# A recurrent layer, attention and a mixture of experts on eight cores: input projections in one go, attention products on VectorE

**Trace summary.** How to read it: one execution, slowest core, us unless ns; L and a number is a source line. 1 busy time by engine, 2 the same in 40 slices (tenths; PEclk the granted TensorE clock), 3 DMA queues, 4 the chain that set the end, 5 groups by cost and what they waited for, 6 DMA issues and landing times.

```text
span 153.3 us, 1835 instructions; the slowest of 8 cores (150.1 to 153.3 us)
## 1 busy us (share of the span) xinstructions
PE 120.1 (78%) x558; PEld 85.6 (56%) x558; DVE 101.8 (66%) x337; ACT 61.6 (40%) x135; POOL 58.0 (38%) x59
## 2 busy tenths in 40 slices
PE   0564999999999974737270499999999999999920
PEld 0312444444444634626150377999889889999920
DVE  2899990789989996768999779923223396003482
ACT  3015011910003148386511855556863157763300
POOL 6000006093000028280994099633755905440011
PEclk9996599999999999555555556999999999999995
DMA  4899999200000000000000000000000000200002
GB/s 69 211 309 312 336 345 325 124 0 0 0 0 4 0 0 2 0 0 0 2 0 0 0 0 4 0 0 0 2 4 0 0 2 4 68 0 0 0 0 68
DMA packets 4041, 8.41 MB, mean 55 GB/s; under 512 B 448, under 2 KB 1472, under 8 KB 3776
## 3 DMA queue, kind: packets, MB, share of 16 engines
q1 hardware_dynamic: 4032, 8.31, 17.6%
HBM read 7.78 MB, written 0.52 MB: 54 GB/s over the span
## 4 chain that ended last, share of the span: by engine, by line
PE 58%; DVE 17%; issue 9%; ACT 9%; POOL 2%; DMA 1%; POOLq 1%; DVEq 0%; ACTq 0%
PE sums L938 17%; PE rest L1040 12%; PE sums L1025 5%; PE rest L954 4%; PE sums L1026 4%; PE sums L1027 4%; DVE scores L574 3%; ACT xprev L804 2%; PE rest L991 2%; DVE prod L222 2%; PE rest L961 1%; DMA vecs<-vecs_dram 1%; DVE etmp L395 1%; DVE prod L232 1%; PE rest L978 1%
## 5 line engine op out<-in xcount | busy, mean ns | idle before, releaser
L1040 PEld LDWEIGHTS rest<-ew,xprev 128*128 128x128 f32 x240 | 29.0, 192 | 1.2
L1040 PE MATMUL rest<-ew,xprev 128*128 128x128 f32 x240 | 29.0, 275 | 0.0
L938 PE MATMUL sums<-xprev,tableT 128*128 128x512 f32 x56 | 27.3, 636 | 0.0
L288 POOL TENSOR_TENSOR rs<-var_eps,minus_half 128x4 f32<-128x4 f32 x10 | 10.1, 1011 | 43.3 <-DVE var_eps L539 43.3
L847 ACT ACTIVATE xprev<-sums 128x512 f32<-128x512 f32 x32 | 18.2, 608 | 12.2 <-PE sums L1027 11.8
L660 DVE SCALAR_TENSOR_TENSOR z<-rest,gates,z 128x128 f32<-128x128 f32 x28 | 8.0, 344 | 20.9 <-PE rest L1040 20.9
L938 PEld LDWEIGHTS sums<-xprev,tableT 128*128 128x128 f32 x56 | 11.2, 208 | 11.9 <-issue 11.9
L1025 PE MATMUL sums<-l_high,ew_low 128*128 128x512 f32 x32 | 14.9, 465 | 0.2 <-POOL l_low L320 0.2
L315 POOL TENSOR_TENSOR z<-z,post 128x512 f32<-128x512 f32 x8 | 10.1, 1269 | 10.5 <-ACT post L839 10.5
L1026 PE MATMUL sums<-l_low,ew_high 128*128 128x512 f32 x32 | 13.5, 422 | 0.0
L1027 PE MATMUL sums<-l_high,ew_high 128*128 128x512 f32 x32 | 13.4, 420 | 0.0
(11 more groups left out here) (163 smaller groups left out, 213.7 us busy)
## 6 DMA issues: line engine op xcount, KB each, us to landing
xprev<-xprev_dram SPq DMA_DIRECT2D x14, 256.0 KB, 9.2
ew<-ew_dram SPq DMA_DIRECT2D x2, 1024.0 KB, 14.8
xT<-xT_dram SPq DMA_DIRECT2D x2, 256.0 KB, 4.9
x_in<-x_dram SPq DMA_DIRECT2D x1, 512.0 KB, 10.4
out<-z SPq DMA_DIRECT2D x4, 128.0 KB, 1.8
mixw<-mixw_dram SPq DMA_DIRECT2D x1, 384.0 KB, 9.6
win<-win_dram SPq DMA_DIRECT2D x1, 192.0 KB, 8.6
attw<-attw_dram SPq DMA_DIRECT2D x1, 164.0 KB, 10.4
```

The source lines that it names most:

```text
L288: g.tensor_tensor(rs[:, n, half(q)], var[:, half(q)], minus_half[:], ALU.pow).then_inc(rstd_sem, 1)
L938: last = t.matmul(bank[q][part], tableT[:, j, part, :], xprev[:, q, j, :], start=(j == 0), stop=(j == NCH - 1))
L1040: last = t.matmul(moe_bank(q, e, n)[:, cols(n)], hT[:, q, e % 2, f, cols(n)], ew2[:, e, f, :], start=(f == 0), stop=(f == NF - 1))
```

**Timings so far.**

| what | value |
|---|---|
| median of 3 runs | 154.75 us (154.41 to 155.09) |
| the profiled execution, its own time | 155.12 us |
| its span on the slowest core | 153.3 us (cores 150.1 to 153.3) |
| busy: TensorE, VectorE, ScalarE, GpSimd | 120.1, 101.8, 61.6, 58.0 us |
| chain that ended last, by engine | TensorE 58%, VectorE 17%, ScalarE 9%, GpSimd 2%, issue 9% |
| TensorE busy, 28 to 44 us | 16.00 of 16.00 us, granted clock 1.00 |
| TensorE busy, 66 to 90 us | 10.58 of 24.00 us, granted clock 0.50 |
| VectorE busy, 66 to 84 us | 16.54 of 18.00 us |
| TensorE busy, 90 to 108 us | 18.00 of 18.00 us, granted clock 0.87 |

**Computes.**

```python
def _layernorm(x, axis=-1, eps=1e-05): ...

def _L0_ffn_ref(hidden_states, ...):      # S positions, B sequences, H = 128; 16 heads of 8, 4 of them for k and v
    ln1_out = _layernorm(hidden_states, ln1_weight, ln1_bias)
    qkv = jnp.einsum('sbh,oh->sbo', ln1_out, qkv_weight)
    ...
    scores = jnp.einsum('sbhd,tbhd->bhst', q, k) * scale
    scores = jnp.where(causal, scores, jnp.finfo(scores.dtype).min)
    probs = jax.nn.softmax(scores, axis=-1)
    attn = jnp.einsum('bhst,tbhd->sbhd', probs, v).reshape(S, B, H)
    hidden_after_attn = hidden_states + jnp.einsum('sbh,oh->sbo', attn, proj_weight)
    x = _layernorm(hidden_after_attn, ln2_weight, ln2_bias).reshape(-1, H)
    gate = jax.nn.softmax(jnp.einsum('th,eh->te', x, router_weight), axis=-1)
    top_probs, top_idx = jax.lax.top_k(gate, TOP_K)
    h_mid = jax.nn.gelu(jnp.einsum('th,ehf->etf', x, moe_w1))
    expert_out = jnp.einsum('etf,efh->eth', h_mid, moe_w2)
    ...
    return hidden_after_attn + moe_out

x = _layernorm(x + _L0_attn_ref(x, ...))     # the recurrence
x = _layernorm(x + _L0_ffn_ref(x, ...))
```

**Patch.** Four things are done. The fourth input projection (second half, second part) is issued with the other three, into a pair of banks that the first half does not use. All score and value products of the attention are VectorE's. The first half's input of the attention is normalised on VectorE, so that half needs no shift from GpSimd for it. The order of some work is changed: on VectorE the first half's residual comes ahead of the second half's score sums, and the router's top logit and gate of the first half come ahead of the value products of the second; on ScalarE the second half's transposed input is evacuated ahead of the first half's normalised residual input, and evac_l2 of the first half comes ahead of the second half's exp; on TensorE the transposes of the second half's xh2 and its routing come one expert later.

```diff
...
         qkv_ps, qkv_done = sem("qkv_ps"), sem("qkv_done")
         scores_done = sem("scores_done")
         qk_dve, pv_dve = sem("qk_dve"), sem("pv_dve")
-        qk_pool, shift_done, exp_done = sem("qk_pool"), sem("shift_done"), sem("exp_done")
-        probs_done, pv_pool, att_done = sem("probs_done"), sem("pv_pool"), sem("att_done")
+        shift_done, exp_done = sem("shift_done"), sem("exp_done")
+        probs_done, att_done = sem("probs_done"), sem("att_done")
         attT_ps, attT_done, proj_ps, h2_done = sem("attT_ps"), sem("attT_done"), sem("proj_ps"), sem("h2_done")
         varC, rstdC, xh2_done = sem("varC"), sem("rstdC"), sem("xh2_done")
         l2_ps, l2T_done, l2_high_done, l2_low_done = sem("l2_ps"), sem("l2T_done"), sem("l2_high_done"), sem("l2_low_done")
...
             return a.unsqueeze(1).to_broadcast([P, HALF, P])
-        u_bank = [(bank[1][2], bank[1][3]), (bank[0][3], bank[1][3])]
+        u_bank = [(bank[1][2], bank[1][3]), (bank[0][2], bank[0][3])]
         table_bank = [bank[1][0], bank[1][1]]
         bo, bo2 = derived[:, 0:1], derived[:, 1:2]
         qkv_w, proj_w, router_w = attw[:, 0:QKV], attw[:, QKV:QKV + D], attw[:, QKV + D:]
-        POOL_S = [(0, 1), (4, 5, 6)]
-        DVE_S = [(2, 3), (7,)]
         def qk_product(g, s):
...
                 pool.wait_ge(rstd_sem, q + 1)
                 g.tensor_tensor(shifts[:, n, half(q)], minus_mean[:, m, half(q)], rs[:, n_rs, half(q)], ALU.mult).then_inc(shift_sem, 1)
-            def qk_products(q):
-                pool.wait_ge(qkv_done, 4 * q + 4)
-                for s in POOL_S[q]:
-                    qk_product(g, s).then_inc(qk_pool, 1)
-
-            def pv_products(q):
-                pool.wait_ge(probs_done, q + 1)
-                for s in POOL_S[q]:
-                    pv_product(g, s).then_inc(pv_pool, 1)
-
             def sum_base(q):
                 pool.wait_ge(h2_done, q + 1)
                 pool.wait_ge(x1_done, q + 1)
...
             def rstd_xh(q):
                 rstd(varB, rstdB, 1, var_eps[:, 4, :], q)
-                shift(rstdB, shiftB, 2, 1, 1, q)
+                if q:
+                    shift(rstdB, shiftB, 2, 1, 1, q)
             def rstd_x1(q):
                 rstd(varB, rstdX, 2, var_eps[:, 1, :], q)
...
                 rstd_y(q)
                 rstd_xh(q)
                 rstd_x1(q)
-            qk_products(0)
-            pv_products(0)
-            qk_products(1)
             rstd_xh2(0)
             split_l2(0)
-            pv_products(1)
             sum_base(0)
             add_weighed(0, 0)
             add_weighed(0, 1)
...
             def normalise_tile(dst, src, m, n_rs, n):
                 return v.tensor_scalar(dst, src, moments[:, m, n, 0:1], rs[:, n_rs, n:n + 1], ALU.subtract, ALU.mult)
+            def normalise_xh():
+                dve.wait_ge(rstdB, 1)
+                for n in tiles(0):
+                    last = normalise_tile(xh[:, 0, cols(n)], z[:, n, :], 1, 1, n)
+                last.then_inc(xh_done, 1)
+
             def scores_products(q):
                 dve.wait_ge(qkv_done, 4 * q + 4)
-                for s in DVE_S[q]:
+                for s in tiles(q):
                     last = qk_product(v, s)
                 last.then_inc(qk_dve, 1)
...
                 return v.tensor_reduce(scores[:, s, 0:s + 1, :].rearrange("p t h -> p (t h)"),
                                        prod[:, ROW[s]:ROW[s + 1], :].rearrange("p t (h d) -> p (t h) d", d=HD), AX.X, ALU.add)
-            def scores_sums(q, n):
+            def scores_sums(q):
                 dve.wait_ge(qk_dve, q + 1)
-                scores_sum(DVE_S[q][n])
-
-            def scores_pool_sum(q, k):
-                dve.wait_ge(qk_pool, sum(map(len, POOL_S[:q])) + k + 1)
-                last = scores_sum(POOL_S[q][k])
-                if k == len(POOL_S[q]) - 1:
-                    last.then_inc(scores_done, 1)
+                for s in tiles(q):
+                    last = scores_sum(s)
+                last.then_inc(scores_done, 1)
             def scores_shift(q):
                 dve.wait_ge(scores_done, q + 1)
...
             def values_products(q):
                 dve.wait_ge(probs_done, q + 1)
-                for s in DVE_S[q]:
+                for s in tiles(q):
                     last = pv_product(v, s)
                 last.then_inc(pv_dve, 1)
             def values_sums(q):
                 dve.wait_ge(pv_dve, q + 1)
-                for s in (*DVE_S[q], *POOL_S[q]):
-                    if s in POOL_S[q]:
-                        dve.wait_ge(pv_pool, sum(map(len, POOL_S[:q])) + POOL_S[q].index(s) + 1)
+                for s in tiles(q):
                     last = v.tensor_reduce(att[:, q, cols(s)], values(s), AX.X, ALU.add)
                 last.then_inc(att_done, 1)
...
             split_ew1()
             enter(1)
             scan(1)
-            for q in range(2):
-                stats_y(q)
-                centre_y(q)
-                add_y(q)
-                stats_z(q)
+            stats_y(0)
+            centre_y(0)
+            add_y(0)
+            stats_z(0)
+            normalise_xh()
+            stats_y(1)
+            centre_y(1)
+            add_y(1)
+            stats_z(1)
             scores_products(0)
-            scores_sums(0, 0)
-            scores_sums(0, 1)
-            scores_pool_sum(0, 0)
-            scores_pool_sum(0, 1)
+            scores_sums(0)
             scores_shift(0)
             softmax(0)
             values_products(0)
             values_sums(0)
             scores_products(1)
-            scores_sums(1, 0)
-            scores_pool_sum(1, 0)
-            scores_pool_sum(1, 1)
             residual(0)
-            scores_pool_sum(1, 2)
+            scores_sums(1)
             scores_shift(1)
+            top_logit(0)
             softmax(1)
-            top_logit(0)
+            gate(0)
             values_products(1)
-            gate(0)
             values_sums(1)
             residual(1)
             accumulate(0, 4)
...
             def normalise(dst, src, n_rs, n_shift, n):
                 return a.activation(dst, src, ACT.Identity, bias=shifts[:, n_shift, n:n + 1], scale=rs[:, n_rs, n:n + 1])
-            def normalise_xh(q):
-                act.wait_ge(rstdB, q + 1)
-                act.wait_ge(shiftB, q + 1)
-                for n in tiles(q):
-                    last = normalise(xh[:, q, cols(n)], z[:, n, :], 1, 2, n)
+            def normalise_xh():
+                act.wait_ge(rstdB, 2)
+                act.wait_ge(shiftB, 1)
+                for n in tiles(1):
+                    last = normalise(xh[:, 1, cols(n)], z[:, n, :], 1, 2, n)
                 last.then_inc(xh_done, 1)
             def normalise_x1(q):
...
                 evac_out(q)
                 gelu_mixer(q)
             preload(2, ACT.Exp)
-            normalise_xh(0)
             evac_ln(0)
             evac_qkv(0)
-            normalise_xh(1)
-            normalise_x1(0)
+            normalise_xh()
             evac_ln(1)
             exp_scores(0)
+            normalise_x1(0)
             evac_qkv(1)
             normalise_x1(1)
             evac_att(0)
             normalise_xh2(0)
+            evac_l2(0)
             exp_scores(1)
-            evac_l2(0)
             exp_gates(0)
             preload(3, ACT.Gelu_apprx_tanh)
             gelu_expert(0, 0)
...
             weigh(0, 3)
             gelu_expert(0, 5)
             normalise_xh2(1)
+            gelu_expert(0, 6)
             evac_l2(1)
-            gelu_expert(0, 6)
             gelu_expert(0, 7)
             for e in range(NE):
                 gelu_expert(1, e)
...
             def project_in(q, part):
                 pe.wait_ge(win_loaded, 16)
                 pe.wait_ge(xT_loaded[q], 16)
-                if part and q:
-                    pe.wait_ge(rot_done, q)
                 t.matmul(u_bank[q][part], win[:, part, :], xT[:, q, :], start=True, stop=True).then_inc(u_ps, 1)
             def transpose_table(j):
...
             def mix_skip(q):
-                pe.wait_ge(rot_done, 1)
+                pe.wait_ge(rot_done, 2 - q)
                 pe.wait_ge(wrest_loaded, 16)
                 t.matmul(bank[q][2], win[:, 2, :], xT[:, q, :], start=True, stop=False)
...
             def mlp_in(q):
                 pe.wait_ge(outT_done, 2 * q + 1)
-                pe.wait_ge(rot_done, 2)
+                pe.wait_ge(rot_done, 2 - q)
                 t.matmul(bank[q][3], mixw[:, 2, :], outT[:, q, :], start=True, stop=True).then_inc(z_ps, 1)
...
             project_in(0, 0)
             project_in(0, 1)
             project_in(1, 0)
+            project_in(1, 1)
             pe.wait_ge(ident_ready, 1)
             transpose_table(0)
             transpose_table(1)
...
                 prefix(0, j)
                 if j + 2 < NCH:
                     transpose_table(j + 2)
-                if j == 4:
-                    project_in(1, 1)
             for j in range(NCH):
```

(6 more changed lines are left out.)

**Forecast.** The prediction took TensorE alone as the limit in the prefix sums and from the first expert on, with a chain across four engines between. It summed 0.86 + 0.6 + 0.55, about 2.0 us, to 152.7 us, range 150.9 to 154.7.

**Effect.** The change made the kernel slower by about half a per cent:

| | median, us | range, us | runs |
|---|---|---|---|
| before | 154.92 | 153.98 to 155.81 | 20 |
| changed | 156.03 | 154.76 to 167.13 | 20 |

A forecast was written before the change was run, and what follows sets the result against it.

The forecast's parts named there:

- The step that failed: Second half's attention: GpSimd's value products go to VectorE at 1.33 us for 1024 elements; att complete at about the same distance.
- The other side, as it was named: Value products: 2.94 us comes of strided output, not GpSimd; about 3 us more, TensorE waits, about 155.6 us; slower 0.15.
- The second half's score products: Second half's attention: three GpSimd score products go to VectorE, about 2.8 us, hidden by the first half's residual ahead.
- The fourth projection ahead of the tables: First term, prefix products: the projection falls into time in which TensorE waits; all that follows comes 0.86 us earlier.
- The first half's normalising on VectorE: Second term, first half's attention input: 1.66 us on ScalarE becomes 0.9 us for four tiles on VectorE; about 1.2 us off.
- The first half's products on VectorE: Third term, against the change: two sequences' products cost VectorE 0.5 us for scores, none to 0.2 us for values.
- Normalising and products together: Second and third terms, up to the first expert: about 0.6 us earlier, with the first term 1.5 us.
- The later place of the second transposes of xh2: TensorE, second half: transposing xh2 later removes a wait of 0.55 us.

**Why the prediction was wrong: value products were priced like score products.**

A time of 152.7 us was forecast, faster by 2.0 us; the kernel became slower by a ratio of 1.0056.

**The cause.** In the changed kernel att of the second half is complete 3.80 us later than before, counted from the transposes of the first half's att, and TensorE, which used to find it ready, waits 2.1 to 2.9 us for it on every core. The second half's value products, all on VectorE now, take 7.45 us (core 7); the forecast needed them to be short. The delay stands at the end of softmax already (3.65 us), and the value products, which written in rows pay it back, don't as they are. With these products for sequences 4, 5 and 6 put back on GpSimd alone, the kernel took 153.13 us and the wait was 0.61 us at most; with all of them on VectorE but written to consecutive elements, they took 3.82 us, there was no wait, and the kernel took 152.51 us.

**The step that failed.** The prediction priced the value products at the score product's rate, 1.33 us for 1024 elements (4.3 us for the second half's four), read the value product's 2.94 us as a collision with GpSimd, and so kept att in time. Both the stride and the collision are in those 2.94 us, and only one goes away with GpSimd's products: on VectorE the product of 1024 elements took 1.22 us in rows, 2.04 us transposed where GpSimd did not hold it up, and 2.94 us beside GpSimd's products. A value product writes with a step of as many elements as the sequence has terms (8 elements, 32 bytes, for the last one). Undisturbed, the four took 6.33 us transposed and 3.82 us in rows: 2.5 us are the step's. The other 1.1 us (7.45 - 6.33) are a collision again, with GpSimd's next sum, which had started 0.28 us ahead of the last product. The Trainium skill, "SBUF — State Buffer", section "Door 1: The DMA port swizzle", says that accesses which move to a new line of 16 bytes each time are penalised. The trace agrees: 419 and 415 ns at a step of 2 elements in place of 1, but 1062 against 683 ns at a step of 4. The same note has strides of up to four float32 values free. The trace does not bear that out, as a step of 3 already took 661 against 550 ns; here the measurement decides. The Trainium skill, "SBUF — State Buffer", section "Who interferes with whom", says that a VectorE instruction with two inputs in SBUF and a GpSimd one that reads SBUF contend, and that issue order decides which of them is blocked. The trace agrees, in both directions: a product of 3.15 in place of 2.04 us where the sum started 0.28 us ahead, a sum of 2.92 in place of 1.27 us where the product started 0.17 us ahead. With starts 0.07 us apart, the sum first, the sum was the one stretched (3.13 us), so recorded starts that close don't tell the order.

**The other side, as it was named.** That the 2.94 us came of the strided output was the prediction's strongest way to a slower kernel, with 155.6 us and 15%. Its mechanism came in part (the stride, and a collision beside it). Its time came close to the 155.8 us measured by luck: about 3 us more for the products, less the 2.3 us that att had to spare by the prediction itself, leave a wait of 0.7 us and some 153.4 us. The spare time was lost elsewhere: it was 1.3 to 1.6 us on seven of the eight cores, and the second half's scores used it up.

**The second half's score products.** They were to cost nothing: about 2.8 us more on VectorE (by the rate of 1.33 us it is 3.0 us), hidden by the first half's residual ahead of the score sums. The products took 2.6 us more (3.82 against 1.21 us for the one that VectorE had), and the residual was not delayed (VectorE still waited 0.23 us for its input). But all four score sums stand behind the residual now, where three stood ahead of it: they are done 2.61 us later, counted from the transposes of the first half's att (9.85 against 7.24 us), and softmax 3.65 us later (15.85 against 12.20 us), as the top logit, now ahead of softmax's sums, waits for the router. So this step failed too. It is the short value products that would have paid for it: in rows they and the gate took 5.84 us from softmax to the sums of the values, transposed 9.48 us, and 9.33 us before, when GpSimd made three of them.

**A time that fits by luck.** With the value products in rows, near the rate that the prediction gave them, the kernel took 152.51 us, and 152.7 us was forecast. The other terms don't bear that out: the projection was worth 0.95 us more than forecast, the first half 1.5 us less, and the score products were not free.

**The fourth projection ahead of the tables.** Right in direction, too small: 0.86 us were forecast, and the prefix products end 1.81 us earlier in the mean of the cores. Alone it made the kernel faster by 2.1 us (152.73 against 154.82 us; ratio 0.9831, interval 0.9780 to 0.9882). Beyond the projection's own time, TensorE's clock differed. Where it stood at 1.00 from 14 to 20 us, the prefix products took 26.00 us before (cores 1 and 4) and 25.14 us in the changed kernel (six cores), which is the projection's 0.86 us; at 0.72 they took 26.8 us in the changed kernel, at 0.52 they took 28.48 us before, with the projection among them. In the mean of the cores they took 27.17 and 25.56 us, so 0.75 us beyond the projection are the clock's, and 0.2 us an earlier start. On the slowest core of before, TensorE had stood idle for 3.06 us ahead of the tables and the granted clock of the next stretch (14 to 20 us) was 0.52, nearly all of it at 1.2 GHz; on core 3 of the changed kernel it had been idle for 1.70 us, and the clock was 1.00, which is 2.4 GHz. Six of eight cores before were below 1.00 in that stretch, two of eight after. The idle time alone doesn't decide it: in the changed kernel core 0 had been idle for 1.48 us and had 0.72, core 5 for 2.12 us and had 1.00.

**The first half's normalising on VectorE.** 1.2 us were forecast, 0.88 us measured: four tiles take 1.11 us and not 0.9 us, as the same operation did at the end of the kernel before (1.11 us from 150.04 us on, of which the prediction took the last two tiles' 0.51 us). That the second half's statistics, pushed back by it, would end before the scores need VectorE was wrong: q, k and v were ready at 61.90 us and the score products started at 63.31 us.

**The first half's products on VectorE.** 0.5 to 0.7 us were forecast against the change; the stretch from the transposes of xh to those of att grew by 1.76 us. The products themselves are some 0.9 us of it (1.69 for 1.17 us, 2.15 for 1.80 us); the exp, held up behind an evacuation, is another 0.9 us (VectorE idle for 1.35 us where it was 0.48 us). That the score products start 0.5 us later behind the transposes of xh is made up again, as their sums wait for GpSimd no more. Normalising and products together were to bring 0.6 us and cost 0.9 us, so the first expert started 1.02 us and not 1.5 us earlier.

**The later place of the second transposes of xh2.** The wait of 0.55 us went, as forecast. It shows as 0.3 us on seven cores; on core 3 the clock fell to half behind the wait for att (0.57 from 102 to 106 us), and the stretch behind took 1.2 us more than before (51.51 against 50.27 us).

Left open: what sets TensorE's clock ahead of the prefix products; how much of the wait would go if the top logit and the gate were put back behind softmax and the value products, which the trace prices at 1.1 and 2.0 us of VectorE; and whether the rest of the change without the value products is worth anything (153.13 us with it, 152.73 us with the projections first and nothing else; the intervals overlap).

**What to carry to other kernels.**

Before an elementwise product goes to another engine, price it by the same access pattern on that engine with nothing running beside it; an operation of the same shape with consecutive writes is not that price. When a duration has two possible reasons, a stride and a neighbour at the same port, and the change removes only one of them, the forecast has to hold for the other too. And a result that the critical engine used to find 1.5 us early in the mean of the cores (2.3 us on the slowest alone) has only that much to lose: 3.8 us more on the way to it became a wait of 2.4 us. So count everything that the change puts ahead of such a result, on every core, and not only the work that moved.

**What the runs showed of the hardware that was not expected.**

- Transposed writes of float32 on VectorE: 1.55 us for 768 elements at a step of 6 elements, 0.95 us in rows; at a step of 3 already 0.66 against 0.55 us for 384 elements; at a step of 2 no difference (0.42 us each).
- A copy of 8 elements on VectorE took 2.86 us (two cores) or 1.1 us (six cores) beside GpSimd's products, and 0.17 us without them.
- One projection more in an otherwise idle stretch of TensorE went with a full granted clock in the stretch that followed on most cores, and the kernel gained at least 1.8 us by it, with 0.86 us of work moved. The prefix products took 0.95 us less beyond that, and those of cores at a clock of 1.00 took 0.86 us less and no more; this is read from the traces of one execution each.
